# A graph network on one core: one ring of PSUM banks, and polynomial terms stacked before they are weighed

**Trace summary.** The page is one execution under the profiler, slowest core; times in us unless marked ns, Lnnn a source line. Parts: engine busy times, 40 slices in busy tenths (PEclk is TensorE's granted clock), DMA queues, the critical chain, the costliest instruction groups (busy, mean ns, idle before and its releaser), DMA issues.

```text
span 282.4 us, 4037 instructions
## 1 busy us (share of the span) xinstructions
PE 267.2 (95%) x1633; PEld 147.8 (52%) x1633; DVE 129.1 (46%) x228; ACT 86.3 (31%) x158; POOL 107.7 (38%) x97
## 2 busy tenths in 40 slices
PE   7888999999999999999999999999999999999980
PEld 7664575464656556456365344443664644545340
DVE  1427854747400003047766567668510100346662
ACT  2451483452330312234244242232230110122230
POOL 0513737569420000021842634689810000037642
PEclk9999999999999999999999999999999999999996
DMA  7999762300105231200001101100000000000022
GB/s 238 407 354 369 266 224 116 150 2 0 38 27 198 53 135 49 100 2 0 0 2 37 37 2 38 37 2 0 0 2 0 3 0 0 0 2 0 2 71 78
DMA packets 7218, 21.49 MB, mean 76 GB/s; under 512 B 672, under 2 KB 4832, under 8 KB 5408
## 3 DMA queue, kind: packets, MB, share of 16 engines
q1 hardware_dynamic: 6944, 20.97, 20.0%
q0 software_dynamic: 256, 0.26, 0.5%
HBM read 19.14 MB, written 2.10 MB: 75 GB/s over the span
## 4 chain that ended last, share of the span: by engine, by line
PE 85%; DMA 5%; POOL 3%; ACT 3%; issue 2%; DVE 1%; SPq 1%; POOLq 1%
PE pt L377 57%; PE folded L398 13%; PE turned L335 7%; DMA b_sb<-in_L_gnn_bias_dram 3%; PE turned L384 3%; PE folded L393 3%; DMA a_rows<-in_adj_dram 3%; ACT at L482 2%; POOL rstd L729 1%; PE folded L384 1%; PE turned L410 1%; PE folded L335 1%; POOLq L80 1%; POOL w_sb L710 0%; POOL w_sb L712 0%
## 5 line engine op out<-in xcount | busy, mean ns | idle before, releaser
L729 POOL TENSOR_TENSOR rstd<-var_eps,minus_half 128x8 f32<-128x8 f32 x32 | 52.1, 1641 | 146.0 <-DVE var_eps L609 146.0
L377 PE MATMUL pt<-at,z 128*64 128x512 f32 x384 | 85.3, 595 | 0.0
L490 ACT ACTIVATE pt_sb<-pt 128x512 f32<-128x512 f32 x48 | 28.7, 597 | 136.6 <-PE pt L377 136.4
L377 PE MATMUL pt<-at,xf 128*64 128x512 f32 x256 | 57.5, 595 | 0.0
L377 PEld LDWEIGHTS pt<-at,z 128*64 128x64 f32 x384 | 26.6, 137 | 49.3 <-issue 48.0
L627 DVE TENSOR_TENSOR z<-turned,inv_sum 128x512 f32<-128x512 f32 x16 | 11.1, 691 | 73.1 <-PE turned L384 73.1
L617 DVE TENSOR_TENSOR xf<-y,rstd 128x512 f32<-128x512 f32 x32 | 27.9, 873 | 29.8 <-POOL rstd L729 29.8
L377 PEld LDWEIGHTS pt<-at,xf 128*64 128x64 f32 x256 | 18.0, 137 | 31.9 <-issue 31.3
L482 ACT ACTIVATE at<-turned 128x512 f32<-128x512 f32 x44 | 25.3, 594 | 20.8 <-PE turned L335 13.1
L377 PE MATMUL pt<-at,centred 128*64 128x512 f32 x128 | 29.1, 595 | 1.5 <-ACT at L482 1.5
L335 PEld LDWEIGHTS turned<-ident,a_rows 128*128 128x128 f32 x176 | 23.9, 208 | 11.4 <-issue 11.4
(11 more groups left out here) (77 smaller groups left out, 202.3 us busy)
## 6 DMA issues: line engine op xcount, KB each, us to landing
a_rows<-in_adj_dram SPq DMA_DIRECT2D x14, 1024.0 KB, 6.6
a_rows<-in_adj_dram SPq DMA_DIRECT2D x4, 512.0 KB, 5.7
centred<-in_x_dram SPq DMA_DIRECT2D x8, 256.0 KB, 4.8
out_dram<-xf SPq DMA_DIRECT2D x8, 256.0 KB, 2.1
w_sb<-in_L_gnn_weight_dram POOLq DMA_DIRECT2D x2, 64.0 KB, 6.5
b_sb<-in_L_gnn_bias_dram POOLq DMA_DIRECT2D x2, 32.0 KB, 7.5
w_rows<-in_L_gnn_W_dram POOLq DMA_DIRECT2D x2, 16.0 KB, 5.3
w_sb<-in_L_gnn_weight_dram POOLq DMA_DIRECT2D x2, 16.0 KB, 6.6
```

The costliest lines, as they stand in the source:

```text
L377: last = nc.tensor.matmul(pt[n % 2][g * feat:(g + 1) * feat, :], source[:, g * tiles + c, :], at[q % AT_SLOTS][:, g, c, :], start=(c == 0) ...
L490: nc.scalar.activation(pt_sb[n % 2][:, :], pt[n % 2][:, :], ACT.Copy).then_inc(pt_copied, 1)
L729: nc.gpsimd.tensor_tensor(cols_of(rstd, q), cols_of(var_eps, q), minus_half[:, :], ALU.pow)\
```

**Old kernel.**

| | before |
|---|---|
| median of 3 runs (lowest to highest) | 284.33 us (284.05 to 285.84) |
| the profiled execution, its time and its span | 284.23 us, 282.4 us |
| granted TensorE clock, mean | 0.991 of full |
| busy PE / PE weight loads | 267.2 us (95%) / 147.8 us |
| busy DVE / ACT / POOL | 129.1 / 86.3 / 107.7 us |
| chain that ended last | PE 85%, DMA 5%, POOL 3%, ACT 3% |
| matmuls of the products (L377) on PE | 171.9 us (85.3 + 57.5 + 29.1) |

**Task.**

```python
def layernorm(x): return (x - mean(x)) / sqrt(var(x) + 1e-5)      # over the 64 features

x = layernorm(x + (adj / clip(adj.sum(2, keepdims=True), 1.0)) @ x)      # MEAN
x = layernorm(x + (adj @ x) @ W1.T)                                      # LINEAR
d = adj.sum(-1) ** -0.5
L = eye - d[:, :, None] * adj * d[:, None, :]
T = [eye, L];  T += [2 * L @ T[1] - T[0]];  T += [2 * L @ T[2] - T[1]]
x = layernorm(x + sum(T[k] @ x @ w2[k] for k in range(4)) + b2)          # CHEB0, 1, 2
x = layernorm(x + adj @ (x @ w3) + b3)                                   # CONV
```

**Change tried.** The four `folded`, the two `turned` banks and the borrowed use of `pt[1]` become one ring of six banks, which all turns and folds take in order. ScalarE copies x/d and the product of CHEB0 into the lower and upper 64 partitions of `first_two`, one tile for each graph of the pair, and those of CHEB1 and CHEB2 into `last_two`, each copy being two instructions of 64 partitions x 512. After the products of CHEB2's section, `mix` weighs and sums all four terms with four matmuls (128 x 64 weights, 512 columns), ScalarE copies the sum, and TensorE turns it back with four transposes; the four `weigh` calls per pair are gone. In a section CHEB2 is now folded last. W1 is turned eight jobs and one product later, and its weights prepared later. `at` has 6 slots and not 7, and the jobs stand in other sections.

```diff
-AT_SLOTS = 7
+AT_SLOTS = 6
 A_BUFS = 4
+LAST_SLOTS = 3
+RING = 6
...
-    [(CHEB1, 3), (CHEB2, 0)], [(CHEB2, 1), (CHEB2, 2)],
+    [(CHEB2, 0), (CHEB1, 3)], [(CHEB2, 1), (CHEB2, 2)],
...
+def fold_order(section):
+
+    return [step for step in section if step[0] != CHEB2] + [step for step in section if step[0] == CHEB2]
...
-JOBS_IN = [4, 4, 3, 1, 2, 2, 3, 4, 4, 3, 2] + [0] * 12
+JOBS_IN = [4, 4, 2, 1, 1, 1, 1, 2, 5, 5, 4, 2] + [0] * 11
...
-        turned = [bank(f"turned{k}") for k in range(2)]
-        folded = [bank(f"folded{k}") for k in range(SLOTS)]
-        early_banks = (turned[0], turned[1], folded[2], folded[3])
+        ring = [bank(f"ring{k}") for k in range(RING)]
...
+        def stack_source(use, g):
+            own = slice(g * feat, (g + 1) * feat)
+            if use[0] == "x":
+                return bank_of(use)[own, :]
+            return (pt if use[0] == CHEB2 else pt_sb)[pt_of(*use)][own, :]
+
+        def stack_place(use, g):
+            q = use[1]
+            if use[0] in ("x", CHEB0):
+                return first_two[q % SLOTS][g][0:feat, :] if use[0] == "x" else first_two[q % SLOTS][g][feat:P, :]
+            own = last_two[q % LAST_SLOTS][g]
+            return own[0:feat, :] if use[0] == CHEB1 else own[feat:P, :]
...
             def fold(s, q, narrow=False):
-                rows_t = pt_sb[pt_of(s, q)]
                 if s == CHEB0:
-                    use = ("x", q)
-                    pe.wait_ge(over_d_done, linear_count(q))
-                    wait_taken(pe, held_before(use))
-                    for t in range(tiles):
-                        last = nc.tensor.transpose(bank_of(use)[:, t * P:(t + 1) * P],
-                                                   x_over_d[q % SLOTS][:, 2 * t:2 * t + 2, :], ident[:, :])
-                    last.then_inc(turned_done, 1)
-                pe.wait_ge(pt_copied, product_count(s, q))
-                if s in (CHEB0, CHEB1):
-                    wait_taken(pe, held_before((s, q)))
-                    turn_product(bank_of((s, q)), s, q).then_inc(turned_done, 1)
-                    if s == CHEB0:
-                        weigh(q, rows_t, fold_v[1], True).then_inc(fold_done, 1)
-                        pe.wait_ge(xt_copied, linear_count(q))
-                        weigh(q, xt_sb[q % 2], fold_v[0], False).then_inc(x_folded, 1)
-                    else:
-                        weigh(q, rows_t, fold_v[2], False).then_inc(fold_done, 1)
-                elif s == MEAN:
-                    if q in (2, 3):
-                        wait_taken(pe, ("job", EARLY - 4 + q))
-                    elif q >= SLOTS:
-                        pe.wait_ge(y_done, norm_count(CONV, q - SLOTS))
-                    turn_product(folded[q % SLOTS], s, q).then_inc(fold_done, 1)
-                elif s == LINEAR:
-                    if q == 0:
-                        pe.wait_ge(folds_set, 12)
-                    pe.wait_ge(y_done, norm_count(MEAN, q))
-                    weigh(q, rows_t, fold_1, True, narrow).then_inc(fold_done, 1)
-                elif s == CHEB2:
-                    weigh(q, rows_t, fold_v[3], False, narrow).then_inc(fold_done, 1)
+                    turn_x(q)
+                if s == CHEB2:
+                    pe.wait_ge(sum_copied, q + 1)
+                    use = ("sum", q)
                 else:
-                    weigh(q, rows_t, fold_3, True, narrow).then_inc(fold_done, 1)
+                    pe.wait_ge(pt_copied, copy_count(s, q))
+                    use = (s, q)
+                wait_taken(pe, use)
+                if s in (LINEAR, CONV):
+                    if (s, q) == (LINEAR, 0):
+                        pe.wait_ge(folds_set, 8)
+                    weigh(bank_of(use), pt_sb[pt_of(s, q)], fold_1 if s == LINEAR else fold_3, narrow)\
+                        .then_inc(bank_filled, 1)
+                else:
+                    turn_product(bank_of(use), s, q).then_inc(bank_filled, 1)
+
+            def mix(q)
...
+                use = ("mix", q)
+                wait_taken(pe, use)
+                wait_stacked(pe, ("x", q))
+                for g in range(2):
+                    nc.tensor.matmul(bank_of(use)[g * feat:(g + 1) * feat, :], fold_first[:, :],
+                                     first_two[q % SLOTS][g][:, :], start=True, stop=False, skip_group_check=True)
+                wait_stacked(pe, (CHEB2, q))
+                for g in range(2):
+                    last = nc.tensor.matmul(bank_of(use)[g * feat:(g + 1) * feat, :], fold_last[:, :],
+                                            last_two[q % LAST_SLOTS][g][:, :], start=False, stop=True,
+                                            skip_group_check=True)
+                last.then_inc(bank_filled, 1)
...
             for job in range(8, 16):
                 turn(job)
-            pe.wait_ge(weights_loaded, 16 * 8)
-            nc.tensor.transpose(pt[1][:, 0:feat], w1_rows[:, :], ident[0:feat, 0:feat]).then_inc(w1_turned, 1)
             fold(MEAN, 0)
-            pe.wait_ge(w1_copied, 1)
             product(MEAN, 1)
             for job in range(16, 24):
                 turn(job)
+            use = ("w1", 0)
+            wait_taken(pe, use)
+            pe.wait_ge(weights_loaded, 16 * 8)
...
                     product(*step)
-
-                narrow = not jobs and all(step[0] in (LINEAR, CHEB2, CONV) for step in section)
-                for n, step in enumerate(section):
+                for s, q in section:
+                    if s == CHEB2:
+                        mix(q)
+
+                narrow = not jobs and all(step[0] in (LINEAR, CONV) for step in section)
+                for n, step in enumerate(fold_order(section)):
                     if n < len(jobs):
                         turn(jobs[n])
...
-            def copy_xt(q):
-                act.wait_ge(turned_done, turn_count(("x", q)))
-                if linear_count(q) > 2:
-                    act.wait_ge(x_folded, linear_count(q) - 2)
-                nc.scalar.activation(xt_sb[q % 2][:, :], bank_of(("x", q))[:, :], ACT.Copy).then_inc(xt_copied, 1)
+            def stack(use):
+                s, q = use
+                if s == "x":
+                    act.wait_ge(bank_filled, fill_count(use))
+                elif s == CHEB2:
+                    act.wait_ge(product_done, product_count(s, q))
+                else:
+                    act.wait_ge(pt_copied, copy_count(s, q))
+                if s in ("x", CHEB0) and q >= SLOTS:
+                    act.wait_ge(bank_filled, fill_count(("mix", q - SLOTS)))
+                elif s in (CHEB1, CHEB2) and q >= LAST_SLOTS:
+                    act.wait_ge(bank_filled, fill_count(("mix", q - LAST_SLOTS)))
+                for g in range(2):
+                    nc.scalar.activation(stack_place(use, g), stack_source(use, g), ACT.Copy).then_inc(stacked, 1)
+
+            def copy_sum(q):
+                n = PRODUCTS.index((CHEB2, q))
+                use = ("mix", q)
+                act.wait_ge(bank_filled, fill_count(use))
+                wait_read(act, *PRODUCTS[n - 2])
+                nc.scalar.activation(pt_sb[n % 2][:, :], bank_of(use)[:, :], ACT.Copy).then_inc(sum_copied, 1)
...
+                order = fold_order(section)
                 for step in section:
-                    copy_pt(*step)
-                for n, step in enumerate(section):
+                    if step[0] == CHEB2:
+                        stack(step)
+                    else:
+                        copy_pt(*step)
+                for s, q in section:
+                    if s == CHEB2:
+                        copy_sum(q)
+                for n, step in enumerate(order):
                     if n < len(jobs):
                         take_turned(jobs[n])
-                    if step[0] == CHEB0:
-                        copy_xt(step[1])
-                    if n > 0 and section[n - 1][0] in NORMS:
-                        square_y(*section[n - 1])
+                    if n > 0 and order[n - 1][0] in NORMS:
+                        square_y(*order[n - 1])
                 for job in jobs[len(section):]:
                     take_turned(job)
-                if section[-1][0] in NORMS:
-                    square_y(*section[-1])
+                if order[-1][0] in NORMS:
+                    square_y(*order[-1])
+                for step in section:
+                    if step[0] in (CHEB0, CHEB1):
+                        stack(step)
+                    if step[0] == CHEB0:
+                        stack(("x", step[1]))
...
             take_turned(10)
             take_turned(13)
-            set_up_weights()
             add_mean(0)
             sum_feat(2)
             centre(2)
             take_turned(18)
             take_turned(21)
             sum_squares(MEAN, 0)
+            set_up_weights()
             add_mean(1)
             normalise(MEAN, 0)
             sum_feat(3)
```

(138 more changed lines are left out.)

85 lines of the change are left out of this document (47 added, 38 removed).

**Forecast.** The prediction took TensorE, busy 95% of the span, to bound the kernel. Its sum was 284.3 - 10.9 (mix) - 2.7 (W1) - 1 (ring) + 2 (ScalarE waits) = 271.7 us; it predicted 272 us, range 267 to 278.

**After the run.** Change in run time: -4.9%.

| | before | after |
|---|---|---|
| median (lowest to highest) | 285.08 us (284.05 to 285.98, 4 runs) | 270.74 us (270.53 to 272.06, 4 runs) |
| span of the profiled execution | 282.4 us | 268.9 us |
| busy PE / PE weight loads | 267.2 / 147.8 us | 256.2 / 126.7 us |
| busy DVE / ACT / POOL | 129.1 / 86.3 / 107.7 us | 126.1 / 120.3 / 107.3 us |

The ratio of the times is 0.951, with a 95% interval of 0.947 to 0.955: the change makes the kernel 4.9% faster. In the two profiled executions the granted clock is nearly the same (mean 0.991 and 0.993 of full).

What follows compares the result with a forecast made beforehand.

Steps and rivals of the forecast that it cites:

- net 1.36 us per pair, 10.9 us in all: On TensorE, per pair: four weighings (3.56 us) give way to a mix (1.76 us) and a turn (0.44 us).
- W1 turned later saves 2.67 us: At the start, TensorE's 2.67 us wait for the weights' DMA goes, if the weights have landed and the adjacency keeps up.
- the ring removes short waits, about 1 us: On TensorE, short waits for two busy banks go, about 1 us.
- some 2 us of waits for ScalarE come back: In CHEB2's sections, the mix needs copies and its turn the copied sum: 0.4 us per section, some 2 us.
- The strongest way to the other side: Product copies queue behind stacks on ScalarE: TensorE waits 1.2 us in each of 14 polynomial sections, 17 us, about 288 us.

**Why the prediction was right.**

The kernel became 14.3 us faster (285.08 to 270.74 us, ratio 0.951, 0.947 to 0.955), against 12.3 us forecast (284.3 to 272). The main cause is that a pair's polynomial terms now cost TensorE 2.2 us in place of 3.56 us: that is 10.9 us for eight pairs. With every other part of the change kept and the terms weighed one by one, the kernel took 283.36 us, 12.6 us more; most of what goes beyond 10.9 us is two waits of 0.70 us for a copy that the mix covers.

**Why the stacked terms are cheap.** Before, each term went through four matmuls with a block-diagonal matrix, half of which is zeros, in 0.89 us. Stacked two high, the weights have no zero half, and each matmul fills only 64 of the 128 weight columns, so that those of the two graphs run side by side: their records start 0.01 us apart. With the same eight records in the mix but terms not stacked and 128 weight columns full of half zeros, the mix took 3.53 us in place of 1.82, and the kernel 284.80 us, with as many matmul records. Long runs of columns alone bring nothing: at 0.43 us for 512 columns a record goes as fast per column as the weighings did (0.89 us for eight records of 128). The Trainium skill, in "TensorEngine Tiling (Array Packing)", section "Theoretical Speedup", gives up to twice the rate where a dimension such as the columns of the weights is 64 or less; these traces agree, with 1.94 times (3.53 over 1.82).

**The step "net 1.36 us per pair, 10.9 us in all"** held. Mix and turn were read from the starts of a product's records, whose form the mix shares; 1.76 us was forecast, 1.72 to 1.82 measured. Reading durations in place of starts would have misled, since they overlap: four records "last" 1.03 us and start 0.86 us apart.

**The step "W1 turned later saves 2.67 us"** held but for 0.1 to 0.3 us. With this part alone the span fell by 2.4 us; in the whole change the second MEAN product starts 2.58 us earlier. TensorE had waited for a small DMA while the adjacency was already there.

**The step "the ring removes short waits, about 1 us"** held in size. Before, three turns of CHEB0 waited for a bank that ScalarE had not yet copied; the turn ahead of each took 0.94 us from start to start (70.96 to 71.90 us for one) in place of 0.44, so 1.5 us in all. With W1 alone moved all three were still there; with the ring and the new order of jobs but no mix they were gone. After, there is one new wait of 0.4 us, that of the last MEAN product for the copy of the job right ahead of it, which the order of the jobs brought and no lack of banks: 1.1 us less in all. With four banks in the ring and not six the kernel took 271.75 us, 1.0 us more; the ring against the banks of before, with the order of jobs kept, was not tried.

**The step "some 2 us of waits for ScalarE come back"** was too high; that was the mis-sized term. Three waits of 0.38 us are in the trace, 1.15 us in all, and only in the second half. I had charged 0.4 us to each of the six sections with CHEB2, 2.4 us rounded down to 2. But where its partner is a CONV product, the partner's fold of 0.9 us stands between the mix and the turn of the sum, and in the first half a job does; neither waits. In the second half, where no job is left, the other two sections with CHEB2 do wait; so does the one with two CHEB1, which I had not listed.

The terms, with these sizes, are 2.6 + 10.9 + 1.1 - 1.15 = 13.45 us; the spans differ by 13.5 us (282.4 to 268.9). The rest of the 14.3 us lies between the medians: that of before rose from 284.33 us, the base of the forecast, to 285.08 us when a fourth run was added.

**The strongest way to the other side**, product copies that queue behind the stacks on ScalarE, did not come about, although ScalarE's work rose by 34 us as forecast. In the fullest section the eight stack copies end at 202.4 us, under products that last until 205.6 us. With 48 further copies ScalarE had 25.4 us more work and the kernel took 273.89 us, 3.15 us more; 2.8 us of it are two turns that start late, in the two sections behind a pair of CHEB0, where 9.6 us of copies no longer fit under 7.0 us of products. The mechanism is real, but the price I gave it was wrong: it is paid by the section that overflows, not by each of the 14.

What no run settles: the order of the jobs and the place of the sum were not tried by themselves. With all of the change but the mix, the span was 281.8 us, 1.8 us above that with W1 moved alone; two waits of 0.70 us for a product copy, which a fold used to cover, are most of it. In the whole change the mix covers these two copies.

**What to carry to other kernels.**

Where TensorE is full, look for matmuls whose weights are half zeros: stacking two terms in the contraction rows and cutting the weights to 64 columns, one half of the bank for each of two operands, did the same sum in half the time, and here paid for 34 us more ScalarE work, which was hidden, and for one turn more a pair. Price such a change by the starts of records of the same form, and place the new matmuls where they cover the copy that TensorE would wait for next. Helper work on another engine was free here as long as it fitted under the products above it: compare it section by section, not by the engine's share of the whole.

**What the runs showed of the hardware.**

- Matmuls did not begin in program order. With the four matmuls of a mix issued by graph, the records show the second graph's first matmul ahead of the first graph's second one, and the kernel took 271.02 against 270.74 us. The Trainium skill says in "TensorE: Matmul & The Clock Gate", "The mechanism", that matmuls start and end in program order; in this trace the starts do not, and the measurement decides. That the program's order is the one in which TensorE got them is inferred from the later start of the second graph's records (0.06 us behind the first's, against 0.01 us). Ends are modelled in the profile, so nothing is said of them.
- Float32 at 128 weight columns: one matmul of 512 columns is two records of 0.43 us, 0.86 us in all, which at the granted clock of 1.00 (the 2.4 GHz level) is 4.0 cycles per column (0.86 us x 2.4 GHz / 512). The Trainium skill, "FP8 and Floating Point Precision", "TensorE Precision Notes", speaks of four passes for true float32; the number agrees.
- A ScalarE copy of 64 partitions x 512 took 0.59 to 0.63 us, one of 128 partitions 0.60 us: half the partitions save nothing.
